# One decoder layer on eight cores: the inverse root mean square of each Mamba layer moved off ScalarE

## The chip, the cores and the metric

The kernel runs on all 8 cores of one Trainium2 chip. Every core computes one sequence of the batch by itself; the cores exchange nothing. The metric is device time in microseconds (us) of the slowest core. A core has four engines that compute: PE (TensorE, matrix products), DVE (VectorE), ACT (ScalarE, functions by tables) and POOL (GpSimd). SP issues DMAs. Each engine works through its own list of instructions in order and waits on semaphores that the others raise.

## The reference

Per core: `x` and a context of 512 tokens by 256 channels. First a layer norm, six Mamba layers and another layer norm, then a stabilised mLSTM cross attention with 4 heads and a gated feed-forward part with dequantised weights, each added to `x`. The change lies in the Mamba layers:

```
for _ in range(depth):                       # depth = 6
    u  = x * rsqrt(mean(x*x, -1) + 1e-5) * rms_w
    xz = u @ W_in;  xs, z = halves of xz     # 512 channels each
    xc = silu(conv over 4 tokens of xs + conv_b)
    dt, B, C = parts of xc @ W_x             # 64, 16 and 16 wide
    delta = softplus(dt @ W_dt + b_dt)
    h_t[n] = exp(delta_t * A[n]) * h_(t-1)[n] + delta_t * B_t[n] * xc_t     # 16 states n
    y = sum_n h[n] * C[n] + Dp * xc
    x = 2 * x + (y * silu(z)) @ W_out
```

The first line of the loop is what the change computes in another way.

## The kernel before

**Stages.** Tokens are the free axis and channels the partitions. The 512 tokens of a layer are done in two halves of 256, so six layers are 12 stages. In a stage there are 16 states, each with two pairs of channel blocks, so 32 slots. In slot q DVE runs one recurrence over 512 columns (`scan`, L768) for state q // 2. ACT makes its decays three slots ahead (`decay`, L476, into `da`), POOL its inputs three states ahead (`b_delta_x`, L700, into `hb`), and PE turns the finished states to token order two slots later (`transposes`, L597, into `ht`). From `ht`, by state, either DVE adds into `acc` (`add_y`, L779 and L782, three slots behind), or ACT scales into `kept`, or ACT scales into `scaled` and POOL adds (`add`, L722). `ON_POOL`, `ON_JOIN` and the rest (`ON_DVE`) say which state goes which way. `ht` has two buffers, so PE can turn a piece only when the piece before last has been read.

**Front and back.** While stage s is scanned, the same engines work out what the next stage needs, the front: `sq` (square of `xT`, ACT L413), `ms` (mean square over the channels, spread to all partitions, PE L540 with a matrix of 1/256), `rms` (ACT L417 logarithm, L419 exponential with scale -0.5, L420 a table load), `u` (product on DVE, L748), `xs` (W_in, PE L548), `cv` (convolution, PE L560), `th` (tanh, ACT L432), `xc` (DVE L753), `z` with `tz` and `g` (the gate), `bc` and `dbc` (dt, B, C), `dl` (PE L579), `sp` (softplus, ACT L450, a table load before and one after it), `dx` (POOL L671). B goes through DRAM and comes back spread over the partitions. The back closes the stage before: joins of `kept`, `acc_p` and `acc` in PE, `yg`, the product with W_out, and `res` (the new `xT`, DVE L796).

**What sets the order.** Written-out tables give for each step of front and back the slot after whose own work it stands in its engine's list: `PE_AT`, `ACT_AT`, `DVE_AT`, `POOL_AT` for the front, `PE_BACK`, `DVE_BACK` (slots over 31 lie in the next window) for the back. `BANKS` gives each product one of three banks of PSUM. A step stands behind the slot's scan on DVE, behind the slot's transposition on PE, and ahead of the slot's decays on ACT. The front of the next stage begins with `sq` at slot 7, since `res` of the stage before stands at slot 39, which is slot 7 of that window.

In POOL's list the slot's front steps stand first, then one `b_delta_x` in each even slot, then the `add` of the state three behind, if that state is in `ON_POOL`.

## Time and profile before

| | |
|---|---|
| median of 3 runs | 831.21 us (823.74 to 835.41) |
| the profiled execution: its own time | 823.2 us |
| span of the profiled core (the slowest) | 821.4 us, the eight cores 813.5 to 821.4 us |
| PE busy | 685.5 us, 83% |
| DVE busy | 654.3 us, 80% |
| ACT busy | 617.4 us, 75% |
| POOL busy | 598.4 us, 73% |
| mean granted TensorE clock of the eight cores | 0.940 to 0.950 |

No engine is full over the whole span, since about 53 us at its start and some 105 us at its end have other work. The twelve stages lie between: the start of `res` (L796) in DVE's list marks them, and two such starts are one stage apart. All rows are of core 6, the slowest. Idle time stands in brackets with what ended it, and a wait for several semaphores is put down to the last.

### The profile page before, as it was taken

What the parts mean: (1) busy time and instruction counts of PE and PEld (TensorE: products, weight loads), DVE (VectorE), ACT (ScalarE), POOL (GpSimd) and SP (SyncE); (2) the same over time, 40 slices, a digit from 0 to 9 for tenths busy, and PEclk for the clock granted to TensorE, in tenths of its full rate; (3) what the DMA queues carried; (4) which work ended last, traced back from release to release, by engine and by line L of the source; (5) the groups of instructions that cost most, each with busy time, mean ns of one, the idle gap of its engine ahead of it and who ended that gap; (6) DMA issues with size and microseconds to landing.
All of it is one profiled execution on the core that took longest, in us unless ns stands there. A gap on an engine that the chain in (4) does not pass through costs nothing. (4 is left out here: it accounts for less than half of the span.)

```text
span 821.4 us, 12598 instructions; the slowest of 8 cores (813.5 to 821.4 us)
## 1 busy us (share of the span) xinstructions
PE 685.5 (83%) x4004; PEld 562.8 (69%) x4004; DVE 654.3 (80%) x849; ACT 617.4 (75%) x1334; POOL 598.4 (73%) x351
## 2 busy tenths in 40 slices
PE   1759989979888898798898887988998887959688
PEld 0647778768777787687777777877787775824344
DVE  3147898998989989988989899899888899654832
ACT  3268978988979899888798898897978988423320
POOL 2069999989899898999789998989897799110000
PEclk9978899999999999998999999999989995975889
DMA  7040300401304004004021030020210300000000
GB/s 160 0 117 0 117 1 1 117 1 21 97 1 103 15 1 117 1 18 101 1 72 46 1 117 2 2 103 2 61 43 2 104 1 0 6 28 0 1 0 26
DMA packets 19332, 32.99 MB, mean 40 GB/s; under 512 B 7874, under 2 KB 12802, under 8 KB 19268
## 3 DMA queue, kind: packets, MB, share of 16 engines
q1 hardware_dynamic: 17394, 32.14, 14.5%
q8 instruction: 33, 0.54, 0.3%
q10 hardware_dynamic: 1874, 0.05, 0.1%
q14 instruction: 31, 0.25, 0.1%
HBM read 31.46 MB, written 0.72 MB: 39 GB/s over the span
## 5 line engine op out<-in xcount | busy, mean ns | idle before, releaser
L768 DVE TENSOR_TENSOR_SCAN hb<-da,hb 128x512 f32<-128x512 f32 x384 | 455.4, 1210 | 33.0 <-ACT da L476 22.6
L700 POOL TENSOR_TENSOR hb<-dx,b_all 128x1024 f32<-128x1024 f32 x192 | 449.6, 2367 | 4.0 <-PE ht L597 2.2
L476 ACT ACTIVATE da<-delta,neg_a 128x255 f32<-128x255 f32 x768 | 328.7, 468 | 33.2 <-DVE hb L768 31.5
L597 PE MATMUL ht<-ident,hb 128*128 128x128 f32 x1536 | 235.0, 284 | 39.6 <-DVE acc L782 17.3
L597 PEld LDWEIGHTS ht<-ident,hb 128*128 128x128 f32 x1536 | 186.4, 146 | 73.8 <-DVE hb L768 47.6
L782 DVE SCALAR_TENSOR_TENSOR acc<-ht,c_tok,acc 128x512 f32<-128x512 f32 x120 | 87.9, 733 | 22.6 <-PE ht L597 21.6
L722 POOL TENSOR_TENSOR acc_p<-acc_p,scaled 128x1024 f32<-128x1024 f32 x36 | 85.0, 2360 | 27.9 <-ACT scaled L510 27.9
L548 PE MATMUL fr<-sq,w_in 128*128 128x256 f32 x384 | 95.1, 387 | 10.8 <-DVE sq L748 10.7
L499 ACT ACTIVATE kept<-ht,c_tok 128x512 f32<-128x512 f32 x144 | 97.4, 677 | 8.7 <-PE ht L597 8.3
L560 PE MATMUL fr<-xs,conv_diag 128*128 128x256 f32 x384 | 90.1, 379 | 0.0
L548 PEld LDWEIGHTS fr<-sq,w_in 128*128 128x128 f32 x384 | 69.7, 193 | 21.5 <-issue 11.6
L614 PE MATMUL fr<-ident,kept 128*128 128x128 f32 x576 | 83.3, 279 | 0.0
L560 PEld LDWEIGHTS fr<-xs,conv_diag 128*128 128x128 f32 x384 | 69.0, 189 | 9.4
L614 PEld LDWEIGHTS fr<-ident,kept 128*128 128x128 f32 x576 | 69.4, 144 | 3.9 <-issue 1.4
L671 POOL TENSOR_TENSOR dx<-delta,xc 128x512 f32<-128x512 f32 x24 | 30.1, 1274 | 37.7 <-ACT delta L450 37.7
L510 ACT ACTIVATE scaled<-ht,c_tok 128x512 f32<-128x512 f32 x72 | 48.4, 672 | 0.0
L645 PE MATMUL fr<-yg,w_out 128*128 128x256 f32 x192 | 46.1, 384 | 0.4 <-DVE yg L790 0.4
L540 PE MATMUL fr<-sq,mean_mat 128*128 128x256 f32 x48 | 15.1, 442 | 27.6 <-ACT sq L413 27.6
L645 PEld LDWEIGHTS fr<-yg,w_out 128*128 128x128 f32 x192 | 34.6, 190 | 4.9 <-issue 0.6
L625 PE MATMUL fr<-xc,d_diag 128*128 128x256 f32 x96 | 31.6, 459 | 5.9 <-ACT c_tok L463 5.9
L432 ACT ACTIVATE xc<-fr 128x512 f32<-128x512 f32 x24 | 14.3, 597 | 26.3 <-PE fr L561 26.3
L540 PEld LDWEIGHTS fr<-sq,mean_mat 128*128 128x128 f32 x48 | 9.1, 211 | 31.3 <-DVE xT L796 15.6
(159 smaller groups left out, 696.5 us busy)
## 6 DMA issues: line engine op xcount, KB each, us to landing
b_all<-b_dram SPq DMA_DIRECT2D x48, 512.0 KB, 8.0
w_in<-in_L_attn_W_in SPq DMA_DIRECT2D x1, 1024.0 KB
w_int<-in_L_ffn_w_gate SPq DMA_DIRECT2D x3, 256.0 KB, 10.0
w_int<-in_L_ffn_w_up SPq DMA_DIRECT2D x3, 256.0 KB, 10.4
w_int<-in_L_ffn_w_down SPq DMA_DIRECT2D x3, 256.0 KB, 8.8
x_nat<-in_x SPq DMA_DIRECT2D x1, 512.0 KB, 3.6
w_out<-in_L_attn_W_out SPq DMA_DIRECT2D x1, 512.0 KB
v<-in_ctx SPq DMA_DIRECT2D x4, 128.0 KB, 6.1
```

The lines of the kernel that those rows point to most:

```text
L476: last = act.activation(da[:, at % DA, t0, 1:], delta[:, s % 2, c, 1:], ACT.Exp, scale=neg_a[:, c, n:n + 1])
L499: act.activation(kept[:, k % KEPT, j, :], src, ACT.Copy, scale=c).then_inc(kept_done, 1)
L510: act.activation(dst, src, ACT.Copy, scale=c).then_inc(scaled_done, 1)
L548: last = pe.matmul(bank(kind, p)[:, piece, :], w_in[:, k, at:at + P], u[:, k, :], start=k == 0, stop=k == DC - 1)
L560: pe.matmul(out_, conv_diag[:, c, k, :], xs[:, c, at:at + T], start=k == 0, stop=False)
L597: last = pe.transpose(ht[:, (JB * m + j) % HT, c * P:(c + 1) * P], hb[:, m % HB, c, j * P:(j + 1) * P], ident[:])
L614: last = pe.matmul(y_bank(p)[:, i, j * P:(j + 1) * P], part[:, j, c * P:(c + 1) * P], ident[:], start=False, stop=last_part and j == JB - ...
L645: last = pe.matmul(bank("o")[:, piece, :], w_out[:, c, piece * P:(piece + 1) * P], yg[:, c, :], start=c == 0 and piece == 0, stop=c == EC ...
L700: pool.tensor_tensor(hb[:, m % HB], dx[:, s % 2], b_all[:, turn % B_SLOTS, n % BN, :].unsqueeze(1).broadcast_to([P, EC, T]), ALU.mult).the ...
L722: pool.tensor_tensor(acc_p[:], acc_p[:], scaled[:, (k - s - 1) % 2], ALU.add).then_inc(pool_added, 1)
L768: dve.tensor_tensor_scan(flat(h), flat(decays), flat(h), 0.0, ALU.mult, ALU.add).then_inc(scanned, 1)
L782: dve.scalar_tensor_tensor(sum_, h, c, sum_, ALU.mult, ALU.add).then_inc(y_added, 1)
```

## The change

The mean square is no longer spread over all partitions by PE and sent through ACT. PE now makes it by token: the squares are the stationary operand and one column of ones the moving one, so that the sums of 256 tokens stand as 128 x 2 numbers in PSUM. DVE multiplies by 1/256 and adds epsilon (`mean`), POOL raises to the power -0.5 (`pow`), DVE spreads the two columns on two diagonal matrices of 128 x 128 (`diag`), and PE multiplies these with a matrix of ones (`rb`), which puts the factor on all partitions for `u` as before. The logarithm, the exponential and the table load behind them leave ACT; the load after the softplus is now of the table that the rest of the stage uses. The tables of slots move with it, and five states change the way in which they are summed.

```diff
-                ON_POOL = (0, 2, 3, 5)
-                ON_JOIN = (6, 8, 9, 11, 12, 14)
+                ON_POOL = (0, 1, 3, 5)
+                ON_JOIN = (4, 7, 8, 11, 12, 14)
...
-                DVE_AT = {('u', 0): 9, ('xc', 0): 16, ('xc', 1): 19, ('g', 0): 19, ('g', 1): 22}
-                ACT_AT = {('sq', 0): 7, ('rms', 0): 8, ('xs', 0): 10, ('xs', 1): 13, ('weights', 0): 28,
...
+                DVE_AT = {('mean', 0): 8, ('diag', 0): 9, ('u', 0): 10, ('xc', 0): 18, ('xc', 1): 18, ('g', 0): 20,
+                          ('g', 1): 22}
+                ACT_AT = {('sq', 0): 7, ('xs', 0): 12, ('xs', 1): 13, ('weights', 0): 31, ('th', 0): 15,
+                          ('th', 1): 17, ('tz', 0): 19, ('dbc', 0): 20, ('tz', 1): 22, ('sp', 0): 23, ('sp', 1): 23,
...
+                PE_AT = {('ms', 0, 0): 7, ('rb', 0, 1): 10, ('xs', 0, 0): 11, ('xs', 0, 1): 11, ('xs', 1, 0): 11,
+                         ('xs', 1, 1): 12, ('cv', 0, 0): 13, ('cv', 0, 1): 13, ('cv', 1, 0): 15, ('cv', 1, 1): 16,
...
+                POOL_AT = {('pow', 0): 8, ('floats', 0): 25, ('dx', 0): 26, ('dx', 1): 26, ('edge', 0): 25}
...
-                                act.wait_ge(ms_done, s + 1)
-                                act.activation(rstd[:], bank("ms")[:, 0, :], ACT.Ln, bias=eps[:, 0:1]).then_inc(rms_log, 1)
-                                act.wait_ge(rms_log, s + 1)
-                                act.activation(bank("ms")[:, 1, :], rstd[:], ACT.Exp, scale=-0.5).then_inc(rstd_done, 1)
-                                act.preload_act_table_set("exp_and_others")
...
-                                    act.preload_act_table_set("natural_log_exp_and_others")
+                                    act.preload_act_table_set("exp_and_others")
...
-                                for k in range(DC):
-                                    last = pe.matmul(bank("ms")[:, 0, :], mean_mat[:], sq[:, k, :], start=k == 0, stop=k == DC - 1)
+                                for j in range(JB):
+                                    for k in range(DC):
+                                        last = pe.matmul(bank("ms")[:, 0, j:j + 1], sq[:, k, j * P:(j + 1) * P], ones_mat[:, 0:1],
+                                                         start=k == 0, stop=k == DC - 1)
                                 last.then_inc(ms_done, 1)
+                            elif kind == "rb":
+                                pe.wait_ge(r_diag_done, s + 1)
+                                for j in range(JB):
+                                    last = pe.matmul(bank("ms")[:, 1, j * P:(j + 1) * P], ones_mat[:], r_diag[:, j, :], start=True, stop=True)
+                                last.then_inc(rstd_done, 1)
...
+                            if kind == "pow":
+                                pool.wait_ge(r_mean_done, s + 1)
+                                pool.tensor_tensor(r_tok[:], r_mean[:], minus_half[:], ALU.pow).then_inc(r_tok_done, 1)
...
+                            if kind == "mean":
+                                dve.wait_ge(ms_done, s + 1)
+                                dve.tensor_scalar(r_mean[:], bank("ms")[:, 0, 0:JB], 1.0 / D, EPS, ALU.mult, ALU.add).then_inc(r_mean_done, 1)
+                            elif kind == "diag":
+                                dve.wait_ge(r_tok_done, s + 1)
+                                dve.tensor_tensor(r_diag[:], ident[:].unsqueeze(1).broadcast_to([P, JB, P]),
+                                                  r_tok[:].unsqueeze(2).broadcast_to([P, JB, P]), ALU.mult).then_inc(r_diag_done, 1)
```

How this moves instructions, at three places. First DVE from `res` on; the rows begin with the line and the operation, a scan is the row that reads `da` and `hb`, and "x2" means two in a row. Before:

```order
L779 TENSOR_SCALAR acc<-ht,c_tok 128x512 [waits y_mm,ct_done,h_tr]
L768 SCALAR_TENSOR_TENSOR hb<-da,hb 128x512 [waits da_done,edge_done]
L796 SCALAR_TENSOR_TENSOR xT<-xT,fr 128x2x256 [waits o_mm]
L768 SCALAR_TENSOR_TENSOR hb<-da,hb 128x512 [waits da_done,edge_done] x2
L748 TENSOR_TENSOR sq<-xT,fr 128x512 [waits rstd_done]
L768 SCALAR_TENSOR_TENSOR hb<-da,hb 128x512 [waits da_done,edge_done] x2
L782 SCALAR_TENSOR_TENSOR acc<-ht,c_tok,acc 128x512 [waits y_added,h_tr]
```

And now (line 796 is the addition here, 813 `res`, 758 `mean`, 761 `diag`, 765 `u`):

```order
L796 TENSOR_SCALAR acc<-ht,c_tok 128x512 [waits y_mm,ct_done,h_tr]
L813 SCALAR_TENSOR_TENSOR xT<-xT,fr 128x2x256 [waits o_mm]
L785 SCALAR_TENSOR_TENSOR hb<-da,hb 128x512 [waits da_done,edge_done]
L796 TENSOR_SCALAR acc<-ht,c_tok 128x512 [waits y_mm,ct_done,h_tr]
L758 TENSOR_SCALAR r_mean<-fr 128x2 [waits ms_done]
L785 SCALAR_TENSOR_TENSOR hb<-da,hb 128x512 [waits da_done,edge_done]
L761 TENSOR_TENSOR r_diag<-ident,r_tok 128x256 [waits r_tok_done]
L785 SCALAR_TENSOR_TENSOR hb<-da,hb 128x512 [waits da_done,edge_done]
L765 TENSOR_TENSOR sq<-xT,fr 128x512 [waits rstd_done]
L785 SCALAR_TENSOR_TENSOR hb<-da,hb 128x512 [waits da_done,edge_done] x5
```

Two scans stood between `res` and `u`; now three scans, one of the two first additions of the stage, `mean` and `diag` do.

Second, PE in the same place, from the products with W_out to the first ones with W_in (L645, L540, L548, L597 before). Before:

```order
L645 MATMUL fr<-yg,w_out 128x256
L597 MATMUL ht<-ident,hb 128x128 [waits y_added,scanned]
L597 MATMUL ht<-ident,hb 128x128 x3
L540 MATMUL fr<-sq,mean_mat 128x256 [waits sq_done,res_done]
L540 MATMUL fr<-sq,mean_mat 128x256
L597 MATMUL ht<-ident,hb 128x128 [waits scaled_done,scanned]
L597 MATMUL ht<-ident,hb 128x128 x3
L597 MATMUL ht<-ident,hb 128x128 [waits scaled_done,scanned]
L597 MATMUL ht<-ident,hb 128x128 x3
L548 MATMUL fr<-sq,w_in 128x256 [waits u_done,yg_done]
```

And now (540 is the sum by token, 546 `rb`, 554 W_in, 603 the transpositions):

```order
L540 MATMUL fr<-ones_mat,sq 128x1 [waits sq_done,yg_done]
L540 MATMUL fr<-ones_mat,sq 128x1 x3
L603 MATMUL ht<-ident,hb 128x128 [waits y_added,scanned]
L603 MATMUL ht<-ident,hb 128x128 x3
L603 MATMUL ht<-ident,hb 128x128 [waits y_added,scanned]
L603 MATMUL ht<-ident,hb 128x128 x3
L603 MATMUL ht<-ident,hb 128x128 [waits scaled_done,scanned]
L603 MATMUL ht<-ident,hb 128x128 x3
L546 MATMUL fr<-r_diag,ones_mat 128x128 [waits r_diag_done]
L546 MATMUL fr<-r_diag,ones_mat 128x128
L603 MATMUL ht<-ident,hb 128x128 [waits scaled_done,scanned]
L603 MATMUL ht<-ident,hb 128x128 x3
```

Four quartets of transpositions stand between `ms` and the first product with W_in, where two did, and `rb` among them.

Third, POOL. Before, the stretch around the first two additions of a stage (L700 is `b_delta_x`, L722 the addition):

```order
L700 TENSOR_TENSOR hb<-dx,b_all 128x1024 [waits saved,h_tr,b_spread_1]
L700 TENSOR_TENSOR hb<-dx,b_all 128x1024 [waits saved,h_tr] x3
L700 TENSOR_TENSOR hb<-dx,b_all 128x1024 [waits saved,h_tr,b_spread_2]
L722 TENSOR_TENSOR acc_p<-acc_p,scaled 128x1024 [waits pool_added,scaled_done]
L700 TENSOR_TENSOR hb<-dx,b_all 128x1024 [waits saved,h_tr]
L722 TENSOR_TENSOR acc_p<-acc_p,scaled 128x1024 [waits pool_added,scaled_done]
```

And now (709, 731 the same two, 677 `pow`):

```order
L709 TENSOR_TENSOR hb<-dx,b_all 128x1024 [waits saved,h_tr,b_spread_1]
L709 TENSOR_TENSOR hb<-dx,b_all 128x1024 [waits saved,h_tr] x2
L677 TENSOR_TENSOR r_tok<-r_mean,minus_half 128x2 [waits r_mean_done]
L709 TENSOR_TENSOR hb<-dx,b_all 128x1024 [waits saved,h_tr]
L731 TENSOR_TENSOR acc_p<-acc_p,scaled 128x1024 [waits pool_added,scaled_done]
L709 TENSOR_TENSOR hb<-dx,b_all 128x1024 [waits saved,h_tr,b_spread_2]
```

`pow` stands ahead of the input of state 7; the inputs of states 7 and 8, which POOL made before it met its first wait, now lie behind it.

## Rows read from the trace of the kernel before

**Rows 1.** Busy us by stretch, three stages, then PEclk, DMA share, GB/s

```profile
230.70:285.40 54.70, 48.12 (x314) 41.78 (x312) 49.38 (x54) 48.22 (x102) 51.85 (x29) 1.00 0.18 45
285.40:340.40 55.00, 48.17 (x313) 41.74 (x312) 49.42 (x54) 48.96 (x109) 47.06 (x26) 1.00 0.19 44
340.40:397.50 57.10, 51.05 (x313) 44.29 (x312) 49.40 (x54) 48.43 (x102) 51.89 (x29) 0.94 0.17 43
```

**Rows 2.** Waits of DVE, stage 285.4 to 340.4: us, times, longest

```profile
DVE hb L768 <- ACT da L476: 2.0, 3, 1.4
DVE acc L782 <- PE ht L597: 1.3, 2, 0.7
```

**Rows 3.** Timeline of DVE, same stage: start, us, line, operation [idle before]

```profile
285.36 0.67 DVE L796 SCALAR_TENSOR_TENSOR xT<-xT,fr 128x512 f32<-128x512 f32 x1
...
288.89 0.69 DVE L748 TENSOR_TENSOR sq<-xT,fr 128x512 f32<-128x512 f32 x1 [0.62 <-ACT fr L419]
...
313.42 0.69 DVE L757 SCALAR_TENSOR_TENSOR g<-g,fr 128x512 f32<-128x512 f32 x1 [1.28 <-ACT g L437]
...
326.50 3.44 DVE L768 TENSOR_TENSOR_SCAN hb<-da,hb 128x512 f32<-128x512 f32 x3
329.86 0.73 DVE L782 SCALAR_TENSOR_TENSOR acc<-ht,c_tok,acc 128x512 f32<-128x512 f32 x1
330.50 1.21 DVE L768 TENSOR_TENSOR_SCAN hb<-da,hb 128x512 f32<-128x512 f32 x1
```

**Rows 4.** Timeline of ACT, same stage

```profile
287.97 0.47 ACT L417 ACTIVATE rstd<-fr,eps 128x256 f32<-128x256 f32 x1
288.48 0.39 ACT L419 ACTIVATE fr<-rstd 128x256 f32<-128x256 f32 x1
288.88 1.28 ACT L420 ACT_TABLE_LOAD   x1
...
298.89 0.60 ACT L432 ACTIVATE xc<-fr 128x512 f32<-128x512 f32 x1 [1.73 <-PE fr L561]
```

**Rows 5.** Timeline of PE, same stage

```profile
286.83 1.10 PE L540 MATMUL fr<-sq,mean_mat 128*128 128x256 f32 x4 [1.35 <-ACT sq L413]
...
289.73 2.83 PE L548 MATMUL fr<-sq,w_in 128*128 128x256 f32 x12 [0.90 <-DVE sq L748]
...
308.24 1.13 PE L570 MATMUL fr<-xc,w_x 128*128 128x256 f32 x4 [0.42 <-DVE xc L753]
309.20 0.60 PE L597 MATMUL ht<-ident,hb 128*128 128x128 f32 x4
309.64 1.89 PE L548 MATMUL fr<-sq,w_in 128*128 128x256 f32 x8
...
318.09 0.63 PE L587 MATMUL fr<-ident,dbc 32*128 32x32 f32 x4
```

**Rows 6.** Busy us by stretch, from the first W_in product to the last `dl`

```profile
289.73:314.42 24.69, 24.27 (x140) 20.86 (x140) 20.22 (x22) 22.55 (x53) 23.20 (x11) 1.00 0.06 12
```

**Rows 7.** Lines and forms, whole run: DVE and POOL, x count, busy, mean ns

```profile
L1244 DVE TENSOR_SCALAR den<-den 128x4 f32<-128x4 f32 x4 | 0.5, 136 | 0.0
L709 POOL TENSOR_TENSOR hb<-hb,carry 128x8 f32<-128x8 f32 x48 | 10.5, 218 | 3.8
```

**Rows 8.** Timeline after the stages: POOL and DVE with operands in SBUF

```profile
721.94 3.13 POOL L931 TENSOR_TENSOR xb<-xin,lnb 128x256 f32<-128x256 f32 x4 [3.60 <-DMA xin<-in_x]
...
722.75 1.74 DVE L1183 SCALAR_TENSOR_TENSOR x<-centred,tok_rstd,xb 128x256 f32<-128x256 f32 x2 [1.71 <-issue]
...
725.61 0.46 DVE L1183 SCALAR_TENSOR_TENSOR x<-centred,tok_rstd,xb 128x256 f32<-128x256 f32 x1
```

**Rows 9.** Timeline of POOL, stage 285.4 to 340.4

```profile
288.13 2.35 POOL L722 TENSOR_TENSOR acc_p<-acc_p,scaled 128x1024 f32<-128x1024 f32 x1 [3.15 <-ACT scaled L510]
...
316.62 0.30 POOL L677 TENSOR_TENSOR edge_a<-neg_a,delta 128x64 f32<-128x64 f32 x1 [2.56 <-ACT delta L450]
```

**Rows 10.** Busy us by stretch where the clock falls in stage 340.4 to 397.5

```profile
372.00:374.00 2.00, 2.00 (x8) 1.33 (x7) 1.95 (x3) 1.99 (x5) 1.55 (x2) 0.50 1.05 217
```

More of the change, by code:

```diff
@@ L68, in build @@
             d_diag = sb(mamba, "d_diag", [P, EC, P])
-            mean_mat = sb(mamba, "mean_mat", [P, P])
+            ones_mat = sb(mamba, "ones_mat", [P, P])
             neg_a = sb(mamba, "neg_a", [P, EC, N])
@@ L127, in _ @@
                         pool.memset(w_x[:], 0.0).then_inc(w_x_zero, 1)
-                        pool.memset(mean_mat[:], 1.0 / D)
+                        pool.memset(ones_mat[:], 1.0)
                         pool.memset(ones_b[:], 1.0)
@@ L224, in build @@
                 sq = sb(s2, "sq", [P, DC, T])
-                rstd = sb(s2, "rstd", [P, T])
+                r_mean = sb(s2, "r_mean", [P, T // P])
+                r_tok = sb(s2, "r_tok", [P, T // P])
+                minus_half = sb(s2, "minus_half", [P, T // P])
+                r_diag = sb(s2, "r_diag", [P, T // P, P])
                 u = sq
@@ L262, in build @@
                 consts = sem("consts")
-                sq_done, ms_done, rms_log, rstd_done, u_done = (
-                    sem("sq_done"), sem("ms_done"), sem("rms_log"), sem("rstd_done"), sem("u_done"))
+                sq_done, ms_done, r_mean_done, r_tok_done, r_diag_done, rstd_done, u_done = (
+                    sem("sq_done"), sem("ms_done"), sem("r_mean_done"), sem("r_tok_done"), sem("r_diag_done"),
+                    sem("rstd_done"), sem("u_done"))
                 xs_mm, xs_done, cv_mm, th_done, xc_done = (
@@ L337, in build @@
                 DVE_BACK = {('yg', 0): 35, ('yg', 1): 36, ('res', 0): 39}
-                BANKS = {('open', 0): 0, ('open', 1): 1, ('o', 0): 2, ('ms', 0): 2, ('xs', 0): 0, ('xs', 1): 1,
+                BANKS = {('open', 0): 0, ('open', 1): 1, ('o', 0): 2, ('ms', 0): 0, ('xs', 0): 0, ('xs', 1): 1,
                          ('cv', 0): 0, ('cv', 1): 1, ('z', 0): 2, ('bc', 0): 0, ('z', 1): 1, ('dl', 0): 2,
@@ L413, in front @@
                                 act.activation(sq[:], xT[:, :, cols(s)], ACT.Square).then_inc(sq_done, 1)
-                            elif kind == "rms":
-                                act.wait_ge(ms_done, s + 1)
-                                act.activation(rstd[:], bank("ms")[:, 0, :], ACT.Ln, bias=eps[:, 0:1]).then_inc(rms_log, 1)
-                                act.wait_ge(rms_log, s + 1)
-                                act.activation(bank("ms")[:, 1, :], rstd[:], ACT.Exp, scale=-0.5).then_inc(rstd_done, 1)
-                                act.preload_act_table_set("exp_and_others")
                             elif kind == "xs":
@@ L510, in scale_h @@
                             act.activation(dst, src, ACT.Copy, scale=c).then_inc(scaled_done, 1)
+                        act.preload_act_table_set("exp_and_others")
                         act.wait_ge(consts, 1)
@@ L668, in front @@
                             s, par = w + 1, (w + 1) % 2
-                            if kind == "dx":
+                            if kind == "pow":
+                                pool.wait_ge(r_mean_done, s + 1)
+                                pool.tensor_tensor(r_tok[:], r_mean[:], minus_half[:], ALU.pow).then_inc(r_tok_done, 1)
+                            elif kind == "dx":
                                 pool.wait_ge(delta_done, PAIRS * s + p + 1)
@@ L722, in add @@
                             pool.tensor_tensor(acc_p[:], acc_p[:], scaled[:, (k - s - 1) % 2], ALU.add).then_inc(pool_added, 1)
+                        pool.wait_ge(consts, 1)
                         for w in range(-1, STAGES + 1):
@@ L745, in front @@
                             n = PAIRS * s + p + 1
-                            if kind == "u":
+                            if kind == "mean":
[5 more added lines that the diff above has]
+                                                  r_tok[:].unsqueeze(2).broadcast_to([P, JB, P]), ALU.mult).then_inc(r_diag_done, 1)
+                            elif kind == "u":
                                 dve.wait_ge(rstd_done, s + 1)
@@ L796, in back @@
                                 dve.scalar_tensor_tensor(half, half, 2.0, bank("o"), ALU.mult, ALU.add).then_inc(res_done, 1)
+                        dve.memset(minus_half[:], -0.5)
                         dve.memset(xs[:, :, 0:PAD], 0.0)
```

9 lines of the change are left out of this document (3 added, 6 removed), and 5 rows, old and new, of the table PE_AT.

## The prediction

> **What bounds the kernel now.** I read first the stretches of a stage, then the waits of DVE inside one, then the timelines of the engines that it waits for. By the stretches [rows 1] a stage takes 54.70 us or 55.00 us, turn about (later tokens take over states from earlier ones), and 57.10 us where the TensorE clock fell. In each of them DVE is busy for 49.4 us, more than any other engine in the undisturbed ones except POOL's 51.85 in the first, whose average with 47.06 is 49.5. So no engine is full: about 5.6 us of a 55.00 us stage are time in which DVE does nothing. Its waits say for whom: 2.0 us for the decays from ACT, 1.3 us for PE's transpositions [rows 2], 1.28 us for the gate's tanh and 0.62 us for the exponential of the root mean square, both from ACT [rows 3].
>
> The reader should then see why ACT is late. Around the exponential it spends 0.47 + 0.39 + 1.28 = 2.14 us on logarithm, exponential and table load [rows 4]. But ten microseconds later it stands still for 1.73 us, because the convolution from PE is not there [rows 4]. PE in turn runs from the first product with W_in to the last of `dl` for 24.69 us and is busy in 24.27 of them [rows 6]. **From `u` to the gate PE is the bound of the front; ACT and DVE wait for it by turns.** Time that ACT gets back ahead of that run is worth what is left of it behind the run.
>
> **The sum.** I cut a stage at three starts: `res` at 285.36, `u` at 288.89, the next stage's first scan (the second of three that stand between 326.50 and 329.86, so 1.12 apiece and a start at 327.62), the next `res` at 340.40 [rows 1, 3]. That gives 3.53 + 38.73 + 12.78 = 55.04 us.
>
> *From `res` to `u`.* `res` itself holds DVE for 0.58, the next scan 1.12. One of the two additions that stood two slots before `res` now stands between them, 0.64 (329.86 to 330.50) [rows 3]. DVE is then free at 2.34. The sums by token can't start before 1.47 after `res` (286.83) [rows 5]; they are four products with one column, and the nearest row is four entries with 32 columns in 0.63 [rows 5]. A product stands in the trace as two entries, so 1.26, end at 2.73 and some 0.1 to wake DVE: it waits about 0.45. `mean` is like a 128x4 operation, 0.14 [rows 7], done at 2.97. POOL's `pow` has no like; its nearest row by size is 0.22 for 128x8 [rows 7], its dearest neighbour 2.35 for a whole 128x1024 [rows 9]. I take 0.22, since only two numbers a partition are raised, and keep 2.35 for the range. At 0.22 the scan behind `mean` (to 4.10) covers it. `diag` is a DVE operation of 128x256 with both operands in SBUF: 0.46 while POOL rests, 0.87 (1.74 for two) while POOL adds from SBUF [rows 8]. POOL goes on with a large input as soon as `pow` is done, so 0.87, to 4.97. One more scan ends at 6.10 and covers `rb` (0.63 and two handoffs). `u` starts at 6.1: **2.57 us later than before.**
>
> The Trainium skill, "GPSIMD Engine Reference", section 1 (Specifications), says that GpSimd and VectorE contend for SBUF where a VectorE instruction has two SBUF inputs; that speaks against `diag`, and the trace agrees with it (0.87 against 0.46). Without that rule and row a stage would come out 0.41 us shorter.
>
> *From `u` to the next stage's first scan.* The products are the same. Ahead of the gate's last product PE has one quartet of transpositions less, 0.44 (309.20 to 309.64), and the 0.42 us in which it waited for `xc` should go, since the tanh now stands later and `bc` has more ahead of it [rows 5]. The gate's product ended at 311.53 (309.64 + 1.89), `g` began at 313.42, because ACT was behind: the wait of 1.28 [rows 3]. With 2.14 us less to do I let that wait go in full. The waits for decays and transpositions I leave as they are in sum: the convolution's two halves now stand in one slot ahead of a transposition that an addition on DVE needs (state 6), so the waits move there. Behind `g` the list is the same, softplus with its two loads included. So 38.73 - 0.44 - 0.42 - 1.28 = 36.59 us.
>
> *From there to `res`.* One addition fewer: 12.78 - 0.64 = 12.14.
>
> Together 6.10 + 36.59 + 12.14 = 54.83 against 55.04: **-0.2 us a stage.** Eleven stretches from `res` to `res` and the one before the first make about twelve; I count eleven, -2.3 us. The first front has no scans to hide the longer chain: +0.14 + 0.22 + 0.46 + 0.63 - 0.86, and two more handoffs, about +0.8 us. The profiled execution took 823.2 us, so 821.7. It is 8.0 us under the median of the three runs shown, 831.21; in the median's measure (times 831.21 / 823.2) that is 829.7, the predicted time.
>
> *What is moved past what.* POOL waits at `pow` for DVE's `mean`, ahead of the inputs of states 7 and 8, which it used to make before its first wait of 3.15 us [rows 9]. Behind `pow` lie until the next stage's second input 12 large operations of 2.35 (9 inputs, 3 additions), about 4.5 us of small ones and `dx`, and two inputs more, 37.4 us; begun at 3.3 after `res`, they end at 40.7, and the scan that needs both starts at 42.7. That cover is 2.0 us. POOL's wait of 2.56 us for delta [rows 9] goes into the wait at `pow`. ACT's list loses three rows and only one load per stage is gone, as the order of instructions shows; SP's list and the DMAs stay as they were.
>
> **The rivals.**
>
> *ACT's time is worth what it costs.* If DVE's waits for ACT are ACT's own doing and not PE's, 2.14 us a stage come back, 23.5 us in eleven: 799.7, or 807 in the median's measure. For it: 2.0 + 1.28 + 0.62 us of DVE's waits name ACT [rows 2, 3]. Against it: ACT waits 1.73 us for PE in the midst [rows 4].
>
> *The clock falls more often.* Slower. In the stage of 57.10 us the clock stood at 0.50 of full speed, so 1.2 GHz, from 372 on [rows 10], behind a stretch in which PE had just waited for DVE, and the stage lost 2.40 us against 54.70 [rows 1]. The change makes PE quieter: between the squares and the first W_in product stand one-column sums, four short quartets and waits. Place: from `ms` to `u`. Price: 2.4 us a stage at least, and more if the fall meets the convolutions; in nine stages that show none now, +21.6 us, 844.8, or 853. It decides from seven more falls on the slowest core (16.8 us, 2%). Against it: before, the same stretch held waits of 1.35 and 0.90 us [rows 5] and the clock stayed at full speed there.
>
> *`pow` is dear.* At 2.35 us DVE waits in front of `diag` for about 1.3 us in every stage: 2.97 + 0.1 + 2.35 = 5.42 against 4.10. Eleven times 1.32 is 14.5 us: 836, or 844. POOL itself would use up its cover of 2.0 us, and later starts of the inputs would be next.
>
> **How the numbers follow.** A chance of 0.60 for the sum, 0.18 for ACT's rival, 0.12 for the clock, 0.10 for `pow`. My own case has bounds of -0.4 (`diag` as 0.46) and +1.3 (the wait for `g` stays) a stage: 817 to 836, or 825 to 844. The range reaches towards both rivals and leaves out most of each: 810 to 848 us. A measurement of this kernel can tell about 2%, that is 814.6 and 847.8. Faster by more: ACT's rival less a little, 0.17. Slower by more: the clock and a part of `pow`, 0.16. Within: 0.67.
>
> **What would show it.** Right, if `u` starts about 6 us after `res`, the first scan of the next stage some 36.6 us after that, and PE stays full from the first W_in product on, with ACT's wait ahead of the tanh still there or longer. Wrong, if a stage falls below 53.5 us or DVE's wait in front of `diag` names POOL; if `pow` shows over 1 us; if the granted clock falls between `ms` and the first convolution; or if DVE's scans wait for POOL's inputs, which they hardly do now.

## The result, and the profile after

The changed kernel took 857.4 us (854.91 to 860.1), the kernel before 831.21 us: a ratio of 1.0365, 95% interval 1.0289 to 1.0441. It is slower, and the forecast was 829.7 us and no change. (In some executions of any kernel here one die loses over 1% to a lower clock; ratios leave these out, and where too few others were left, stage lengths are given instead.)

First the stretches of a stage: one without a fall of the clock on core 0, one with a fall on core 1, the slowest (columns as in [rows 1]).

```profile
294.20:350.10 55.90, 48.71 (x323) 42.52 (x322) 51.44 (x55) 47.10 (x106) 50.06 (x28) 1.00 0.11 43
361.40:418.10 56.70, 51.14 (x322) 44.26 (x321) 51.48 (x54) 46.68 (x99) 50.10 (x29) 0.94 0.14 43
```

A stage without a fall is called undisturbed. Before, these took 54.70 and 55.00 us turn about [rows 1]; now they take 55.55 and 55.90, and stages with falls up to 59.3. DVE is busy for 51.4 us instead of 49.4. The timeline of DVE in the undisturbed stage, on core 0, shows where:

```profile
294.17 0.69 DVE L813 SCALAR_TENSOR_TENSOR xT<-xT,fr 128x512 f32<-128x512 f32 x1
...
296.73 0.16 DVE L758 TENSOR_SCALAR r_mean<-fr 128x2 f32<-128x2 f32 x1
296.81 1.22 DVE L785 TENSOR_TENSOR_SCAN hb<-da,hb 128x512 f32<-128x512 f32 x1
297.95 2.33 DVE L761 TENSOR_TENSOR r_diag<-ident,r_tok 128x256 f32<-128x256 f32 x1
300.20 1.21 DVE L785 TENSOR_TENSOR_SCAN hb<-da,hb 128x512 f32<-128x512 f32 x1
301.33 0.65 DVE L765 TENSOR_TENSOR sq<-xT,fr 128x512 f32<-128x512 f32 x1
...
310.86 0.75 DVE L799 SCALAR_TENSOR_TENSOR acc<-ht,c_tok,acc 128x512 f32<-128x512 f32 x1 [3.28 <-PE ht L603]
...
336.70 3.44 DVE L785 TENSOR_TENSOR_SCAN hb<-da,hb 128x512 f32<-128x512 f32 x3
...
350.07 0.69 DVE L813 SCALAR_TENSOR_TENSOR xT<-xT,fr 128x512 f32<-128x512 f32 x1
```

`diag` takes 2.33 us, and no wait stands in front of it: the time is inside the instruction. POOL's timeline beside it:

```profile
296.97 0.72 POOL L677 TENSOR_TENSOR r_tok<-r_mean,minus_half 128x2 f32<-128x2 f32 x1 [6.58 <-DVE r_mean L758]
297.65 2.34 POOL L709 TENSOR_TENSOR hb<-dx,b_all 128x1024 f32<-128x1024 f32 x1
299.95 2.54 POOL L731 TENSOR_TENSOR acc_p<-acc_p,scaled 128x1024 f32<-128x1024 f32 x1
```

As soon as `pow` is done POOL takes up an input of 2.34 us, 0.3 us before `diag` starts. The input ends at 299.99, `diag` at 300.28. The last eleven times on this core `diag` lasts 2.32 to 2.55 us, and each time it ends 0.28 us behind POOL's input. An operation that lasts until POOL's ends is called held below, and the meeting of the two the collision.

So `u` starts 7.16 us after `res` (forecast 6.10; 3.53 before). From `u` to the next stage's first scan, the second of the three at 336.70, it is 36.49 us (38.73 before), and from there to `res` 12.25 (12.78 before). Three groups of the page (line, x count, busy, mean ns, idle before and for whom; core 1):

```profile
L785 DVE TENSOR_TENSOR_SCAN hb<-da,hb 128x512 f32<-128x512 f32 x384 | 451.3, 1206 | 12.8 <-POOL hb L709 8.2
L799 DVE SCALAR_TENSOR_TENSOR acc<-ht,c_tok,acc 128x512 f32<-128x512 f32 x120 | 87.9, 732 | 60.5 <-PE ht L603 60.2
L677 POOL TENSOR_TENSOR r_tok<-r_mean,minus_half 128x2 f32<-128x2 f32 x12 | 8.6, 714 | 72.9 <-DVE r_mean L758 72.9
```

The scans' waits for ACT's decays [rows 2] are gone, the additions wait for PE instead (60.5 us in the whole run; 22.6 before). `pow` takes 0.714 us.

The other part is the clock. On core 0 there are 7 stretches at half clock (1.2 GHz), called falls, in the ten stages, on core 1 14, on the slowest core before 2. Most lie where `ms`, `rb` and the first W_in products stand. PE's timeline on core 0, first in the undisturbed stage, then in one that began at 123.82, and the stretches of the latter:

```profile
300.33 0.71 PE L546 MATMUL fr<-r_diag,ones_mat 128*128 128x128 f32 x4 [1.58 <-DVE r_diag L761]
...
302.13 2.83 PE L554 MATMUL fr<-sq,w_in 128*128 128x256 f32 x12 [0.66 <-DVE sq L765]
```

```profile
131.78 4.51 PE L554 MATMUL fr<-sq,w_in 128*128 128x256 f32 x12 [0.66 <-DVE sq L765]
```

```profile
128.00:130.00 2.00, 0.41 (x5) 0.17 (x3) 2.00 (x2) 1.19 (x3) 1.92 (x3) 1.00 0.03 8
130.00:132.00 2.00, 1.34 (x9) 1.14 (x10) 2.00 (x3) 0.91 (x3) 2.00 (x1) 1.00 0.00 0
132.00:134.00 2.00, 2.00 (x6) 1.56 (x6) 2.00 (x3) 1.77 (x4) 2.00 (x3) 0.56 0.02 4
134.00:136.00 2.00, 2.00 (x7) 1.60 (x6) 2.00 (x2) 1.15 (x3) 2.00 (x2) 0.59 0.00 0
```

PE was busy for 0.41 us of the two from 128 on; four microseconds later the W_in products run at half clock, 4.51 us instead of 2.83, and this stage took 57.2 us.

**Where the time went**, as means over the eight cores of the two profiled executions: the first `res` starts 4.9 us later (120.9 to 125.8), ten stages take 56.83 instead of 55.23 us (+16.0), the last stretch, without a front, 43.7 instead of 41.8 (+1.9). That is 22.8 of the 23.7 us between the mean spans (817.4 and 841.1). The two executions, timed by their slowest cores, lie 34.2 us apart (823.2 and 857.4); most of what is left is core 1, whose ten stages with their 14 falls take 57.7 us each.

### The profile page after: what moved, and what is told of

Same layout as the page of the kernel before. It is cut to its first block and busy times, and to the rows that moved or that the text cites. A ratio compares the mean times of both kernels' runs of the same rounds, so it can differ in the third digit from the quotient of the medians.

```text
span 855.6 us, 12793 instructions; the slowest of 8 cores (836.0 to 855.6 us)
## 1 busy us (share of the span) xinstructions
PE 719.8 (84%) x4100; PEld 592.9 (69%) x4100; DVE 679.0 (79%) x874; ACT 598.6 (70%) x1299; POOL 606.3 (71%) x363
## 5 line engine op out<-in xcount | busy, mean ns | idle before, releaser
L785 DVE TENSOR_TENSOR_SCAN hb<-da,hb 128x512 f32<-128x512 f32 x384 | 451.3, 1206 | 12.8 <-POOL hb L709 8.2
L603 PE MATMUL ht<-ident,hb 128*128 128x128 f32 x1536 | 246.5, 292 | 34.9 <-DVE hb L785 13.2
L603 PEld LDWEIGHTS ht<-ident,hb 128*128 128x128 f32 x1536 | 192.8, 151 | 66.9 <-DVE hb L785 46.4
L799 DVE SCALAR_TENSOR_TENSOR acc<-ht,c_tok,acc 128x512 f32<-128x512 f32 x120 | 87.9, 732 | 60.5 <-PE ht L603 60.2
L554 PE MATMUL fr<-sq,w_in 128*128 128x256 f32 x384 | 106.9, 429 | 1.7 <-DVE sq L765 1.5
L554 PEld LDWEIGHTS fr<-sq,w_in 128*128 128x128 f32 x384 | 80.4, 220 | 17.8 <-DVE sq L765 5.9
L620 PE MATMUL fr<-ident,kept 128*128 128x128 f32 x576 | 85.5, 280 | 0.2
L677 POOL TENSOR_TENSOR r_tok<-r_mean,minus_half 128x2 f32<-128x2 f32 x12 | 8.6, 714 | 72.9 <-DVE r_mean L758 72.9
L631 PE MATMUL fr<-xc,d_diag 128*128 128x256 f32 x96 | 28.9, 428 | 11.1 <-ACT c_tok L461 11.1
L540 PE MATMUL fr<-ones_mat,sq 128*128 128x1 f32 x96 | 13.9, 266 | 24.5 <-ACT sq L418 24.5
```

The source lines that it names most:

```text
L554: last = pe.matmul(bank(kind, p)[:, piece, :], w_in[:, k, at:at + P], u[:, k, :], start=k == 0, stop=k == DC - 1)
L603: last = pe.transpose(ht[:, (JB * m + j) % HT, c * P:(c + 1) * P], hb[:, m % HB, c, j * P:(j + 1) * P], ident[:])
L620: last = pe.matmul(y_bank(p)[:, i, j * P:(j + 1) * P], part[:, j, c * P:(c + 1) * P], ident[:], start=False, stop=last_part and j == JB - ...
L785: dve.tensor_tensor_scan(flat(h), flat(decays), flat(h), 0.0, ALU.mult, ALU.add).then_inc(scanned, 1)
L799: dve.scalar_tensor_tensor(sum_, h, c, sum_, ALU.mult, ALU.add).then_inc(y_added, 1)
```

## The experiments

Each kernel is the changed one with the edit shown, unless another base is named; stage means are over ten stages and, unless said, all eight cores.

**1. POOL waits until `diag` is done.** Is it the collision?

```diff
                                 pool.tensor_tensor(r_tok[:], r_mean[:], minus_half[:], ALU.pow).then_inc(r_tok_done, 1)
+                                pool.wait_ge(r_diag_done, s + 1)
```

> The changed kernel with one wait more: POOL starts its next large input only when DVE has written the diagonal matrices. Three theories of the loss. Collision: the diagonal operation took 2.3 us because POOL's input ran beside it, and about 1.5 us a stage hang on that; then it takes 0.46 to 0.6 us here, u starts 5.5 to 6 us after res (7.4 in the change), a stage without a fall of the clock takes 54 to 54.8 us (55.5 to 55.9 in the change), PE's wait for the diagonals is gone, and with it most of the falls of the clock between the sums and the W_in products; the time is 0.98 to 1.00 of the change. Clock: the falls come from the one-column sums and are as many as in the change (about 6 a core in the stages), so a stage gains 1 us at most. Tables: the wait of 4 us in front of the addition of state 6 only grows by what the diagonals give back, and a stage without a fall stays at 55.5 us.

Ratio to the kernel before 0.9959 (0.994 to 0.9979). The stage mean fell from 56.83 to 54.55 us. On core 3, DVE, then POOL:

```profile
342.62 0.69 DVE L814 SCALAR_TENSOR_TENSOR xT<-xT,fr 128x512 f32<-128x512 f32 x1
...
346.39 0.40 DVE L762 TENSOR_TENSOR r_diag<-ident,r_tok 128x256 f32<-128x256 f32 x1
...
348.54 0.69 DVE L766 TENSOR_TENSOR sq<-xT,fr 128x512 f32<-128x512 f32 x1 [0.61 <-PE fr L546]
```

```profile
346.87 2.36 POOL L710 TENSOR_TENSOR hb<-dx,b_all 128x1024 f32<-128x1024 f32 x1 [0.74 <-DVE r_diag L762]
```

`diag` takes 0.40 us, `u` starts 5.92 us after `res`, and POOL pays 0.74 us for it without making DVE wait. Yet the clock falls in nearly every stage, for 3.4 us, where I had expected most falls to go. It now falls earlier, and the W_in products find it nearly recovered (stretches, then PE):

```profile
346.00:348.00 2.00, 1.54 (x8) 1.47 (x8) 1.92 (x3) 1.85 (x5) 1.26 (x2) 0.51 0.00 0
348.00:350.00 2.00, 1.98 (x10) 1.56 (x9) 1.46 (x2) 1.44 (x3) 1.92 (x3) 0.64 0.00 0
```

```profile
349.37 2.86 PE L554 MATMUL fr<-sq,w_in 128*128 128x256 f32 x12
```

One stage of this profile has no fall (core 7, from 231.05 on): it takes 53.80 us, and `u` starts 5.23 us after `res`.

**2. Idle products keep PE busy, the collision stays.**

```diff
+                        def keep_busy(w, times):
+                            if w >= 1:
+                                pe.wait_ge(yg_done, PAIRS * w)
+                                for _ in range(times):
+                                    pe.matmul(fr[:, 1, 0, :], ident[:], w_in[:, 0, 0:T], start=True, stop=True)
```

It is called with 2 ahead of the wait for the squares and with 3 ahead of the wait for `diag`.

> The changed kernel with idle work for PE in its two waits between res and the W_in products: two products of 128x256 with nobody to read them in front of the sums by token, three in front of the product that spreads the factor (from the second stage's front on). Clock: the falls at 4 to 8 us after res are gone or at most 2 a core as in the kernel before, every stage takes 55.5 to 56 us, and the slowest core gains 15 us or more. Collision: the diagonals still take 2.3 us, so no stage comes under 55.5 us, whatever the clock does. Tables: falls gone or not, the wait in front of the addition of state 6 stays 3 us or longer.

Ratio 1.0176 (1.0092 to 1.026). The stretches at half clock are gone from the stages: 79 of 80 take 55.0 to 55.9 us, mean 55.61. That is what the undisturbed stages of the changed kernel take, so the idle products cost nothing here, and the falls of the changed kernel cost 56.83 - 55.61 = 1.22 us a stage.

On cores 0 and 1 one `diag` ahead of the ten stages was held much longer (core 0, DVE, then POOL's first and last entry beside it):

```profile
71.17 16.34 DVE L769 TENSOR_TENSOR r_diag<-ident,r_tok 128x256 f32<-128x256 f32 x1 [0.64 <-POOL r_tok L685]
```

```profile
71.08 2.37 POOL L717 TENSOR_TENSOR hb<-dx,b_all 128x1024 f32<-128x1024 f32 x1
...
82.57 4.66 POOL L717 TENSOR_TENSOR hb<-dx,b_all 128x1024 f32<-128x1024 f32 x2
```

It ends at 87.51, again 0.28 us behind POOL, but behind the last of seven instructions that POOL ran without a pause. Of 218 held operations in the profiles of the changed kernel, of this run and of experiment 8, these two alone outlasted one instruction; why is not shown. They put the first `res` of these cores at 138.9 and 140.3 us, where the other six have 124 to 127.

**3. Both edits** (two idle products at each place).

> POOL waits for the diagonals, and PE has two idle products in each of its two waits. If collision and clock are both at work and nothing else, stages take 54 to 54.8 us with no more falls than before the change, and the time is that of the kernel before or 1% under it. If the tables cost something, a stage without a fall stays above 55 us.

No ratio; two executions gave 818.81 and 821.07 us, where the kernel before had a median of 826.45. The stages take 54.3 and 54.65 us on every core, mean 54.37, without a fall. The differences, 55.61 - 54.37 = 1.24 us for the collision and 54.55 - 54.37 = 0.18 us for the falls without it, are both too small: here `rb` stands behind idle products, `u` waits 0.61 us for it, and the stage takes 54.28 us where the one without falls or idle products in experiment 1 takes 53.80. Experiment 5 has more such stages and gives the prices.

**4. The tables alone.** The old chain (`ms` with `mean_mat`, logarithm, exponential, table load on ACT, in slot 8) under the new tables, banks and split of states.

```diff
-                DVE_AT = {('mean', 0): 8, ('diag', 0): 9, ('u', 0): 10, ('xc', 0): 18, ('xc', 1): 18, ('g', 0): 20,
+                DVE_AT = {('u', 0): 10, ('xc', 0): 18, ('xc', 1): 18, ('g', 0): 20,
...
-                ACT_AT = {('sq', 0): 7, ('xs', 0): 12, ('xs', 1): 13, ('weights', 0): 31, ('th', 0): 15,
+                ACT_AT = {('sq', 0): 7, ('rms', 0): 8, ('xs', 0): 12, ('xs', 1): 13, ('weights', 0): 31, ('th', 0): 15,
```

> The kernel before (logarithm, exponential and the loads on ACT) with the change's tables of slots, its banks and its split of the states; u at slot 10. Tables: the loss is in the order, so a stage takes 55.5 us or more here too, DVE waits about 4 us in front of the addition of state 6, and the time is 1 to 3% over the kernel before. Collision and clock: u starts some 4.6 us after res, a stage takes 54 to 55 us and the falls are two or three a core, so the time is that of the kernel before within 1%.

Ratio 1.0327 (1.031 to 1.0343), stage mean 57.94 us. Worse than either theory said: the clock falls in every stage, and the decays come late (DVE, core 0):

```profile
308.76 1.22 DVE L769 TENSOR_TENSOR_SCAN hb<-da,hb 128x512 f32<-128x512 f32 x1 [2.69 <-ACT da L477]
```

PE shows one way in which the chain on ACT costs time here: a transposition ahead of W_in waits until ACT has read its buffer.

```profile
301.39 1.09 PE L598 MATMUL ht<-ident,hb 128*128 128x128 f32 x4 [3.10 <-ACT scaled L511]
```

W_in starts 8.3 us after `res` or later, though `u` is begun at 4.6. So the new tables give no time by themselves. Under them, taking the chain off ACT without a collision is worth 57.94 - 54.55 = 3.4 us a stage; how much of it are the falls, which meet W_in here and not in experiment 1, is not shown.

**5. The identity in PSUM.** `diag` keeps its size and place, and POOL does not wait, but one operand is no longer in SBUF.

```diff
+                                pe.transpose(bank("ms")[:, 0, P:2 * P], ident[:], ident[:])
...
-                                dve.tensor_tensor(r_diag[:], ident[:].unsqueeze(1).broadcast_to([P, JB, P]),
+                                dve.tensor_tensor(r_diag[:], bank("ms")[:, 0, P:2 * P].unsqueeze(1).broadcast_to([P, JB, P]),
```

> The changed kernel, with the identity matrix laid into PSUM by a TensorE transposition ahead of the squares' wait, so that `diag` reads one operand from PSUM and one from SBUF; POOL does not wait for it. Theory A (a VectorE operation with two operands in SBUF is held until POOL's running instruction ends): `diag` takes about 0.4 us while POOL's 2.35 us addition runs beside it, `u` starts 5.5 to 6.0 us after `res`, undisturbed stages are 54.3 / 54.9 us and the ratio to the kernel before is about 0.995. Theory B (any operation of DVE that writes or reads SBUF beside POOL's addition is held, so the number of operands does not matter): `diag` stays at about 2.3 us, stages stay at 55.5 / 55.9 and the ratio at 1.02 to 1.04.

No ratio; one execution took 822.1 us, where the kernel before had a median of 826.16. Stage mean 54.48 us, `u` 5.86 us after `res`. DVE and POOL on core 0:

```profile
339.98 0.40 DVE L762 TENSOR_TENSOR r_diag<-fr,r_tok 128x256 f32<-128x256 f32 x1
```

```profile
339.69 2.35 POOL L710 TENSOR_TENSOR hb<-dx,b_all 128x1024 f32<-128x1024 f32 x1
```

The same phase as in the changed kernel, 0.29 us into POOL's input, and `diag` takes 0.40 us. With one operand in PSUM it is not held.

Seven stages of this profile have no fall, the first two of cores 0, 3 and 7 and the first of core 1. Two like stages of core 0, one without and one with a fall, and `res` and `u` in the first:

```profile
172.97:226.87 53.90, 48.65 (x323) 42.63 (x322) 49.53 (x54) 47.05 (x106) 49.93 (x28) 1.00 0.13 45
281.35:336.26 54.91, 50.13 (x323) 43.93 (x322) 49.63 (x54) 47.08 (x106) 49.89 (x28) 0.97 0.14 44
```

```profile
172.97 0.69 DVE L814 SCALAR_TENSOR_TENSOR xT<-xT,fr 128x512 f32<-128x512 f32 x1
...
178.13 0.66 DVE L766 TENSOR_TENSOR sq<-xT,fr 128x512 f32<-128x512 f32 x1
```

Without falls the two kinds of stage take 53.55 and 53.90 us, where the changed kernel takes 55.55 and 55.90, and `u` starts 5.16 us after `res` instead of 7.16. **The collision costs 2.0 us a stage** (1.75 by the one stage of experiment 1, where POOL begins its input later). A fall that ends ahead of W_in costs 0.8 to 1.0 us (in the first eight stages, 54.34 to 54.57 and 54.83 to 54.94 with it): `u` then waits some 0.6 us for PE. And without collision and falls a stage is 1.1 us shorter than in the kernel before (53.90 against 55.00).

**6. `diag` on ACT**, two copies of the identity, each scaled by a column of `r_tok`, in ACT's slot 9.

```diff
+                                for j in range(JB):
+                                    last = act.activation(r_diag[:, j, :], ident[:], ACT.Copy, scale=r_tok[:, j:j + 1])
```

> The changed kernel, with `diag` made on ACT by two copies of the identity, each scaled by a column of `r_tok`, instead of on DVE; POOL does not wait. Theory A: DVE never meets POOL there and ACT is not held by POOL, two rows of about 0.25 us each; `u` starts 5.6 to 6.3 us after `res`, stages 54.4 / 55.0, ratio 0.99 to 1.00. Theory C (what costs the time is the length of the detour over `pow` and the identity, whoever makes it): `u` stays 7 us or more after `res`, stages 55.5 / 55.9, ratio 1.02 to 1.04.

Ratio 0.9938 (0.9903 to 0.9972), stage mean 54.50, `u` 6.06 us after `res`; the two copies take 0.68 us together. The detour by itself is affordable when DVE does not meet POOL in it.

**7. PSUM identity and idle products** (two at each place).

> The PSUM identity of the run before the last, and idle TensorE products with 256 columns, two ahead of the squares' wait and two ahead of the product that spreads the root (into the half of a PSUM bank that is overwritten later). If held `diag` and falls of the clock are all that the change cost: no stage with a half-clock stretch, stages 54.2 / 54.8 us on all cores, a ratio of 0.985 to 0.995. If one of them is still there, a stage is 55 us or more.

No ratio; one execution took 818.47 us. On cores 0 to 4 stages take 54.3 and 54.65 us without a fall, as in experiment 3.

**8. The collision in the kernel before**, in which a dead operation of `diag`'s shape stands ahead of `u`.

```diff
+                DVE_AT = {('idle', 0): 8, ('u', 0): 9, ('xc', 0): 16, ('xc', 1): 19, ('g', 0): 19, ('g', 1): 22}
+                                dve.tensor_tensor(idle[:], ident[:].unsqueeze(1).broadcast_to([P, JB, P]),
+                                                  neg_a[:, 0, 0:JB].unsqueeze(2).broadcast_to([P, JB, P]), ALU.mult)
```

> The kernel before, with one DVE operation of `diag`'s shape added in the slot ahead of `u` (128x256, both operands in SBUF, its output read by nobody); nothing of the change is in it. Theory A: wherever a POOL addition from SBUF runs as it starts, the operation lasts until that addition ends (0.4 to 2.7 us by the phase), and the stage grows by up to that, 0.4 to 2.3 us, less what DVE then waits less for ACT. Theory B (the size of such an operation alone sets its time, and the loss in the changed kernel came from its waits): 0.46 to 0.87 us in every stage whatever POOL does, a stage grows by at most 0.9.

Ratio 1.0083 (1.0056 to 1.011). Two stages of core 0 on DVE, and POOL in the first:

```profile
344.92 1.33 DVE L748 TENSOR_TENSOR idle<-ident,neg_a 128x256 f32<-128x256 f32 x1
...
400.11 0.40 DVE L748 TENSOR_TENSOR idle<-ident,neg_a 128x256 f32<-128x256 f32 x1
```

```profile
343.61 2.36 POOL L701 TENSOR_TENSOR hb<-dx,b_all 128x1024 f32<-128x1024 f32 x1
345.97 2.48 POOL L723 TENSOR_TENSOR acc_p<-acc_p,scaled 128x1024 f32<-128x1024 f32 x1
```

It starts 1.31 us into an input that ends at 345.97, and ends at 346.25, again 0.28 behind it. Where POOL rests, at 400, it takes 0.40. The price is not a rate: it is what is left of POOL's instruction, plus 0.28. At 0.40 the operation costs an undisturbed stage nothing (54.66 and 55.01 us), since DVE waited for the exponential there anyway [rows 3]. Held for 1.04, 1.33 and 1.7 us it delays `u` by 0.27, 0.56 and 0.92 us, and such stages without a fall take 54.9, 55.2 and 55.5 us instead of 54.66: the cause acts without anything of the change. The falls are also more (33 on the eight cores instead of 16), and the stage mean is 55.93 against 55.23.

**9 to 13** ask what else the prediction rests on: is PE the bound behind `u`, and is ACT's freed time spare? 9, 10 and 13 build on experiment 1 (54.55 us), 11 and 12 on experiment 5.

**9. Three idle squares on ACT in slot 8**, where the logarithm stood, 1.94 us.

```diff
+                ACT_AT = {('sq', 0): 7, ('idle', 0): 8, ('xs', 0): 12, ('xs', 1): 13, ('weights', 0): 31, ('th', 0): 15,
+                                    act.activation(idle[:], xT[:, :, cols(s)], ACT.Square).then_inc(idle_done, 1)
```

> The kernel in which POOL waits for `diag` (stages 54.4 / 54.85 us), with three idle squares of 128x512 put on ACT in the slot where logarithm and exponential stood, about 2.0 us a stage, output unread. Theory A (PE bounds the front, ACT's freed 2.14 us are worth little): stages stay within 0.5 us of 54.4 / 54.9, ratio to the kernel before 0.995 to 1.005. Theory D (ACT's time is on the path, and the change got it back): stages grow by 1.5 to 2 us, ratio 1.02 or more.

Ratio 1.0313 (1.0245 to 1.0381), stage mean 57.22, more than theory D said. PE and DVE on core 0 show the way:

```profile
301.92 1.08 PE L609 MATMUL ht<-ident,hb 128*128 128x128 f32 x4 [2.16 <-ACT scaled L514]
```

```profile
303.89 0.69 DVE L772 TENSOR_TENSOR sq<-xT,fr 128x512 f32<-128x512 f32 x1 [2.28 <-PE fr L552]
```

ACT reads the turned states later, so a transposition waits for its buffer, and `rb` stands behind that transposition in PE's list; `u` waits for 2.28 us instead of 0.61 and starts 7.5 to 7.6 us after `res` instead of 5.9. The clock then falls for 6.8 us in most stages, which is part of the 2.67 us. Ahead of `u`, ACT's time is on the path.

**10. One convolution product of each channel group made twice**, 4 x 0.38 us on PE behind `u`.

```diff
+                                pe.matmul(out_, conv_diag[:, c, 0, :], xs[:, c, (s % HALVES) * T:(s % HALVES) * T + T],
+                                          start=True, stop=True)
```

> The kernel in which POOL waits for `diag`, with one convolution product of each of the four channel groups made twice (the first copy is overwritten), 4 x 0.38 = 1.5 us of PE work a stage between W_in and the gate. Theory A (PE bounds the stretch from `u` to the gate): stages grow by 1.2 to 1.6 us, ratio 1.01 to 1.025, and DVE waits longer for the transposition of state 6. Theory D (ACT or DVE bounds it): stages grow by less than 0.5 us.

Ratio 1.0171 (1.009 to 1.0253), stage mean 55.99, +1.44 us. Like stages without a fall show it undiluted: 55.35 us (core 0, from 236.34 on) against 53.80 in experiment 1, +1.55 us for 1.55 us more of busy PE (48.86 to 50.41). PE is the bound there.

**11 and 12. The second half of the first convolution pair behind the transpositions of state 6**; in 12 the first tanh is one slot later too.

```diff
-('cv', 0, 1): 13          ('th', 0): 15
+('cv', 0, 1): 14          ('th', 0): 16   (12 only)
```

> The kernel with the identity in PSUM, and the second half of the first convolution pair one slot later, so behind the first transpositions of state 6, for which DVE's addition waits 3.4 us. If that wait is only a matter of order: it falls by about 1.9 us (one half of a pair, 8 products), stages 53 to 54 us, ratio 0.97 to 0.985. If PE is full and DVE merely waits for it in another place: the wait comes back at the tanh or at `xc`, stages 54 to 54.9, ratio 0.99 to 1.00.

> As the run before, with the first tanh one slot later on ACT too, so that ACT makes decays instead of waiting for the later convolution. Expected a little better than the run before if ACT's stop at the tanh had held up the decays (stages 0.3 to 0.8 us shorter); the same if PE alone sets the stretch.

Ratios 0.9895 (0.9852 to 0.9938) and 0.9923 (0.9865 to 0.998), but stage means of 54.49 and 54.47 us against 54.48 for experiment 5, and their stages without a fall take 53.55 and 53.91 us, as in experiment 5: nothing gained by the order. DVE's waits in experiment 11, in two stages of core 0:

```profile
DVE acc L800 <- PE ht L604: 5.1, 6, 1.7
DVE xc L771 <- ACT xc L430: 2.4, 2, 1.2
```

The wait for state 6 fell from 8.1 to 5.1 us in two stages, and 2.4 us came back at `xc`. A wait for an engine that is full only changes its place.

**13. The squares of experiment 9 in slot 14**, behind `u`.

> The same three idle squares as in the run that put them ahead of `u`, now in ACT's slot 14, behind `u` and ahead of the first tanh, where ACT stands still for 1.4 us for the convolution. Theory A (behind `u` PE is the bound, and ACT's time there is spare; the loss of the earlier run came from its place, ahead of the transpositions that `u` has to wait for): stages within 0.5 us of 54.4 / 54.9, and ACT's wait for the convolution nearly gone. Theory D (any 2 us on ACT cost 2 us): stages of 56 us and more, as with the squares in slot 8.

Ratio 0.994 (0.99 to 0.998), stages 54.4 and 54.9 us on cores 0 to 5, and 53.8 without a fall, as in experiment 1. ACT, core 0:

```profile
352.62 1.96 ACT L424 ACTIVATE idle<-xT 128x512 f32<-128x512 f32 x3
...
355.29 0.57 ACT L436 ACTIVATE xc<-fr 128x512 f32<-128x512 f32 x1
```

The tanh no longer waits for the convolution, and 1.96 us on ACT cost nothing. So the same work costs 2.67 us ahead of `u`, falls included, and nothing in this place behind it.

Against the kernel before, experiments 1, 6, 11, 12 and 13 have ratios of 0.9895 to 0.9959; none reaches the 2% that a measurement of this kernel can tell.

## Why the prediction was wrong

The term that failed rests on [rows 8]. One by one its first two rows read (kernel before, core 6):

```profile
722.62 0.72 POOL L931 TENSOR_TENSOR xb<-xin,lnb 128x256 f32<-128x256 f32 x1
```

```profile
722.75 0.87 DVE L1183 SCALAR_TENSOR_TENSOR x<-centred,tok_rstd,xb 128x256 f32<-128x256 f32 x1 [1.71 <-issue]
```

POOL's ends at 723.34 and DVE's at 723.62, 0.28 us behind it: this too is a held operation. By the steps of the prediction:

- **From `res` to `u`: 6.10 us forecast, 7.16 measured. The step that failed is the term `diag`, taken as 0.87 us, measured 2.33.** Up to the start of `diag` it is 3.78 us instead of 4.10; from there to the start of the next scan 2.25 instead of 0.87. Nor did the bounds for `diag`, 0.46 and 0.87, hold it. The rows it rests on were the right ones and were misread: 0.87 us beside POOL [rows 8] was carried over as if it were the price beside any instruction of POOL. The 0.87 us were what was left of an instruction of 0.72; beside one of 2.35 [rows 9] the same reading gives about 2.3. The prediction even named the cause of the phase ("POOL goes on with a large input as soon as `pow` is done") and did not draw the price from it. The Trainium skill, "SBUF — State Buffer", section "SBUF: two separate sides", says that of a VectorE operation with two SBUF inputs and a GpSimd one that reads SBUF the one that starts first keeps the shared ports for its whole instruction, while the other is fully blocked. By that sentence `diag` would have been about 2.3 us, an estimate from the 2.35 of [rows 9]. The trace agrees (2.33 us, and 0.40 in experiments 1 and 5), but for the two of experiment 2 that were held through seven instructions.
- **`mean` 0.14** was 0.16, **`pow` 0.22** was 0.72. That error cost little: the scan behind `mean` covers it, as the prediction said, and the rival in which `pow` is dear did not come. The sums by token took 1.02 us (forecast 1.26).
- **From `u` to the first scan: 36.59 forecast, 36.49 measured; from there to `res` 12.14 and 12.25.** The wait for `g` fell to 0.2 us, and the decays' waits moved to the addition of state 6 (3.28 us), as forecast. That PE is the bound there is shown by experiments 10 and 11, and experiment 13 shows that the time which ACT still has to spare behind `u` is worth nothing. Experiments 4 and 9 correct the reason given: ahead of `u` ACT's time does count, through the buffers of PE's transpositions.
- **The clock rival** came too. **The sum put falls at nothing, because waits of 1.35 and 0.90 us had left the clock alone; that step was wrong.** There are 7 falls on core 0 and 14 on the slowest, where there were 2, so the seven more that it asked for are passed, and the place (from `ms` to `u`) was nearly right: three of core 0's seven falls begin there and four at most 1.3 us behind the start of `u`. Its chance was 0.12. A fall costs 57.2 - 55.5 = 1.7 us when it meets the W_in products, less than the 2.4 taken, and 0.8 to 1.0 when it ends ahead of them (experiment 5). The dear ones are found where W_in starts late, 8.0 us after `res` in the changed kernel and 8.3 in experiments 4 and 9, against 6.7 in experiments 1 and 5; in the changed kernel it is the collision that delays it. Why PE's quieter stretch brings a fall in one stage and none in the next is not shown.
- **Ends.** The first front was forecast at +0.8 us and shows 4.9, of which 1.9 stay in experiment 1. The last stretch, counted as a shortened stage, is 1.9 us longer, and as long in experiment 1 (43.7). In experiment 4, with the new tables and the old chain, it takes 42.9, so 1.1 us go with the tables; no term stood for it, and the rest stays open.

Together, by stage: the kernel before takes 54.85 us without falls and 55.23 with them, the changed kernel 55.61 (experiment 2) and 56.83. So +0.76 without falls and +0.84 by more falls make the +1.60 of the profile. The +0.76 are +2.0 by the collision and about -1.2 by all the rest, as means of ten stages; in like stages the rest is -1.1. The sum's -0.21 holds 0.87 for `diag`; with 0.40 in its place it would be -0.68, so the rest was even better than forecast, and the two steps in bold turned the sign. Why one core has twice the falls of the others stays open.

## What to carry to other kernels

Before you put a VectorE operation with two SBUF operands behind something that GpSimd has just finished, look at what GpSimd takes up next: the price here was the rest of that instruction, twice in 218 cases all that GpSimd then had in a row, and one wait on GpSimd, or an operand in PSUM, removed it. Read a contention row by asking how long the other engine's instruction was, not by the ratio of the two times. Time freed on ACT was worth something here only ahead of the stretch that PE bounds; add dead work on either side of such a point to see where it lies. And dead work that removes a disturbance has a price of its own: compare like stages with and without the disturbance in one run, as in experiment 5, before you subtract two runs.

## What was not expected of the hardware

- A held operation ends 0.28 us after POOL's instruction, and when an addition of POOL follows at once it is longer: 2.54 and 2.48 us behind the held `diag` and the held dead operation, 2.35 elsewhere.
- The scans are not held: the 384 of the changed kernel have a mean of 1206 ns, and the 300 in the middle of core 1 lie between 1189 and 1224 ns, with POOL busy for 50 of 56 us. They read `hb` from SBUF and their decays from PSUM (`da = pb(...)`, a PSUM tensor), which agrees with experiment 5. It agrees with the section of the Trainium skill named above too, which asks for two SBUF inputs.
- A few idle products of 256 columns in a thin stretch of PE's list, four or five a stage, took away the half-clock stretches between `res` and the W_in products altogether (experiments 2, 3 and 7). Where nothing else kept `u` back they cost about as much as the falls: 54.28 us a stage in experiment 3, 54.34 to 54.65 in experiment 1.
